# A decoder layer on eight cores: cross keys grouped 512 + 1,089 instead of 1,024 + 577, with the first shift on GpSimd

### What is the reference?

```python
x = x + self_attn(layernorm(x))                      # 8 heads, causal, 256 tokens
q = layernorm(x) @ Wq + bq                           # cross attention, one head of 128
k, v = ctx @ Wk + bk, ctx @ Wv + bv                  # ctx: 1,601 keys x 64 for each sequence
x = x + softmax(q @ k.T) @ v
x = x + ffn(layernorm(x))                            # 8 experts (top 2) and a shared one, exact gelu
# ffn's output is divided by its largest magnitude in the row
```

### What does the change do?

The early group becomes step 0 alone (keys 0 to 511); steps 1 and 2 (1,089 keys) form the late group. The first shift is worked out by GpSimd in one instruction from step 0's maximum and `q_bias`; its `pow` for column 3 of `rstd` comes after it. VectorE takes the three maxima one after the other and then makes the late shift in two instructions. The second exponential now waits for the late shift. On TensorE, the sum over tiles 0 to 3 goes where two filling matmuls stood, ahead of the wait for the third exponential; the sum over tiles 4 to 7 goes to the late bank. The order of the two scalars in the denominator changes with the groups.

```diff
@@ GpSimd
             rstd_of(2)
+            pool.wait_ge(bias_ready, 1)
+            pool.wait_ge(max0_ready, 1)
+            g.tensor_scalar(shift[:, 0:1], nmax2[:, 0:1], q_bias[:, 0:1], q_bias[:, 0:1], ALU.subtract, ALU.add
+                            ).then_inc(early_ready, 1)
             rstd_of(3)
@@ TensorE
             pe.wait_ge(cprobs_ready, 2)
             turn_run(1)
-            fill(FILL_COPY, 6, 256, start=False)
+            sum_run(0, early_bank, (0, 1), (2, 3)).then_inc(mixed_filled, 1)
             pe.wait_ge(cprobs_ready, 3)
             turn_run(2)
             turn_run(3)
-            sum_run(0, early_bank, (0, 1), ())
-            sum_run(1, early_bank, (), (6, 7)).then_inc(mixed_filled, 1)
+            sum_run(1, late_bank, (4, 5), ())
             pe.wait_ge(crden_ready, 1)
             for n in range(2):
                 last = tr(crden_bank[:, n * P:(n + 1) * P], crden[:, n:n + 1].to_broadcast([P, P]), ident[:])
             last.then_inc(crden_turned, 1)
-            sum_run(2, late_bank, (8, 9), ())
+            sum_run(2, late_bank, (), ())
             sum_run(3, late_bank, (), (KT - 2, KT - 1)).then_inc(mixed_filled, 1)
@@ ScalarE
             act.wait_ge(early_ready, 1)
             exp_keys(0, cprobs[:, 0:2 * T], even[:, T:3 * T], 0)
-            exp_keys(1, cprobs[:, 2 * T:4 * T], even[:, 5 * T:7 * T], 0)
-            act.wait_ge(low_ready, 1)
-            exp_keys(2, cprobs[:, EARLY:NK], late_scores, 1)
+            act.wait_ge(late_ready, 1)
+            exp_keys(1, cprobs[:, 2 * T:4 * T], even[:, 5 * T:7 * T], 1)
+            exp_keys(2, cprobs[:, SECOND:NK], late_scores, 1)
@@ VectorE
-            q_bk = q_bias[:]
-            step_max(0, even[:, T:3 * T])
-            link(step_max(1, even[:, 5 * T:7 * T]))
-            link(d.scalar_tensor_tensor(out=low[:, 0:1], in0=nmax2[:, 0:1], scalar=nmax2[:, 1:2], in1=q_bk,
-                                        op0=ALU.min, op1=ALU.subtract))
-            d.tensor_tensor(shift[:, 0:1], low[:, 0:1], q_bk, ALU.add).then_inc(early_ready, 1)
+            step_max(0, even[:, T:3 * T]).then_inc(max0_ready, 1)
+            step_max(1, even[:, 5 * T:7 * T])
             link(step_max(2, late_scores))
-            link(d.scalar_tensor_tensor(out=low[:, 1:2], in0=nmax2[:, 2:3], scalar=q_bk, in1=low[:, 0:1],
-                                        op0=ALU.subtract, op1=ALU.min))
-            d.tensor_tensor(shift[:, 1:2], low[:, 1:2], q_bk, ALU.add).then_inc(low_ready, 1)
+            dve.wait_ge(max0_ready, 1)
+            link(d.scalar_tensor_tensor(out=low[:, 0:1], in0=nmax2[:, 0:1], scalar=nmax2[:, 1:2], in1=nmax2[:, 2:3],
+                                        op0=ALU.min, op1=ALU.min))
+            d.tensor_scalar(shift[:, 1:2], low[:, 0:1], q_bias[:, 0:1], q_bias[:, 0:1], ALU.subtract, ALU.add
+                            ).then_inc(late_ready, 1)
...
-            link(d.scalar_tensor_tensor(out=total[:, 0:1], in0=cden[:, 0:1], scalar=cden[:, 1:2], in1=rescale[:],
-                                        op0=ALU.add, op1=ALU.mult))
+            link(d.scalar_tensor_tensor(out=total[:, 0:1], in0=cden[:, 0:1], scalar=rescale[:], in1=cden[:, 1:2],
+                                        op0=ALU.mult, op1=ALU.add))
```

More of the change, by code:

```diff
@@ L31 @@
 ORDER = (0, 2, 4, 6, 1, 3, 5, 7)
-EARLY = 1024
+SECOND = 1024
 STEPS = [((0, 256, 0, 0), (256, 512, 0, 1)),
-         ((512, 768, 256, 2), (768, EARLY, 256, 3)),
-         ((EARLY, 1313, 512, 4), (1313, NK, 512, 5))]
+         ((512, 768, 256, 2), (768, SECOND, 256, 3)),
+         ((SECOND, 1313, 512, 4), (1313, NK, 512, 5))]
 HALF = [[(lo, hi) for lo, hi, _, _ in parts] for parts in zip(*STEPS)]
@@ L148, in decoder_half @@
         raw, qx, q_bias = sb("raw", [P, P + 1]), sb("qx", [P, P]), sb("q_bias", [P, 1])
-        nmax2, low, shift = sb("nmax2", [P, 3]), sb("low", [P, 2]), sb("shift", [P, 2])
+        nmax2, low, shift = sb("nmax2", [P, 3]), sb("low", [P, 1]), sb("shift", [P, 2])
         cprobs, cprobsT = sb("cprobs", [P, NK]), sb("cprobsT", [P, KT, P])
@@ L190, in decoder_half @@
         rstd_turned = sem("rstd_turned")
-        cscore_filled, early_ready, low_ready = sem("cscore_filled"), sem("early_ready"), sem("low_ready")
+        cscore_filled, early_ready, late_ready = sem("cscore_filled"), sem("early_ready"), sem("late_ready")
+        max0_ready = sem("max0_ready")
         cprobs_ready, cprobs_turned = sem("cprobs_ready"), sem("cprobs_turned")
@@ L225, in decoder_half @@
         late_width = STEPS[2][0][1] - STEPS[2][0][0]
-        late_scores = odd[:, BANK - late_width:BANK - late_width + NK - EARLY]
+        late_scores = odd[:, BANK - late_width:BANK - late_width + NK - SECOND]
         def tile_rows(j):
```

### Where does the old version spend its time?

One profiled execution on the slowest core, in us unless ns is written; L12 is line 12 of the kernel. 1 busy time (PEld: TensorE's weight loads), 2 busy tenths in 40 slices (PEclk: granted clock), 3 DMA queues, 4 the chain that ended last, 5 costly groups with the idle time before them and its releaser, 6 DMA issues.

```text
span 47.7 us, 1069 instructions; the slowest of 8 cores (47.3 to 47.7 us)
## 1 busy us (share of the span) xinstructions
PE 43.2 (91%) x388; PEld 37.2 (78%) x388; DVE 25.6 (54%) x84; ACT 26.2 (55%) x89; POOL 7.0 (15%) x25
## 2 busy tenths in 40 slices
PE   1999999999999996999999999999999999999400
PEld 1989988559946665868886789999999999999200
DVE  1008525499870223696971412892688995277430
ACT  0935426499958142019764941399999947620000
POOL 5652860000000040000000031019200000000000
PEclk9999999999999999999999999999999999999999
DMA  0370799999999998999979200000000000000001
GB/s 0 93 237 2 179 333 367 271 208 309 289 320 309 333 330 289 320 361 368 277 223 273 72 4 0 7 0 0 0 0 0 0 0 0 14 0 0 0 0 55
DMA packets 1733, 6.96 MB, mean 146 GB/s; under 512 B 320, under 2 KB 832, under 8 KB 1344
## 3 DMA queue, kind: packets, MB, share of 16 engines
q1 hardware_dynamic: 1440, 6.43, 43.9%
q10 hardware_dynamic: 288, 0.46, 3.3%
HBM read 6.83 MB, written 0.07 MB: 145 GB/s over the span
## 4 chain that ended last, share of the span: by engine, by line
PE 90%; DVE 3%; issue 1%; ACT 1%
PE even L522 18%; PE odd L535 17%; PE odd L320 8%; PE even L430 5%; PE even L379 4%; PE even L477 4%; PE odd L391 3%; PE even L469 3%; PE odd L430 2%; PE odd L483 2%; PE even L329 2%; PE odd L469 2%; PE even L361 1%; PE odd L361 1%; PE odd L323 1%; PE odd L335 1%
## 5 line engine op out<-in xcount | busy, mean ns | idle before, releaser
L535 PE MATMUL odd<-expert_in,hid 128*128 128x128 f32 x72 | 9.0, 275 | 0.0
L535 PEld LDWEIGHTS odd<-expert_in,hid 128*128 128x128 f32 x72 | 8.5, 192 | 0.0
L651 ACT ACTIVATE hid<-even,ffn_in 128x128 f32<-128x128 f32 x24 | 6.5, 368 | 1.3 <-PE even L522 1.3
L522 PE MATMUL even<-x3T,expert_in 128*128 128x128 f32 x48 | 6.4, 277 | 0.0
L320 PE MATMUL odd<-zeros 128*128 128x128 bf16 x41 | 5.1, 286 | 1.0 <-DVE zeros L666 1.0
L522 PEld LDWEIGHTS even<-x3T,expert_in 128*128 128x128 f32 x48 | 5.8, 192 | 0.0
L275 POOL TENSOR_TENSOR rstd<-var_eps,minus_half 128x1 f32<-128x1 f32 x4 | 2.2, 550 | 21.9 <-ACT squares L566 20.7
L320 PEld LDWEIGHTS odd<-zeros 128*128 128x128 bf16 x41 | 4.2, 134 | 1.2 <-DVE zeros L666 1.0
L651 ACT ACTIVATE hid<-pre,ffn_in 128x128 f32<-128x128 f32 x12 | 3.6, 388 | 0.8 <-DVE pre L772 0.8
L808 DVE SCALAR_TENSOR_TENSOR acc<-odd,mix,acc 128x128 f32<-128x128 f32 x8 | 2.8, 351 | 2.0 <-PE odd L535 1.9
L522 PE MATMUL even<-x3cT,expert_in 128*128 128x128 f32 x24 | 3.0, 278 | 0.0
(11 more groups left out here) (194 smaller groups left out, 79.8 us busy)
## 6 DMA issues: line engine op xcount, KB each, us to landing
expert_in<-expert_w SPq DMA_DIRECT2D x3, 1536.0 KB, 14.9
down_b_in<-down_b SPq DMA_DIRECT2D x1, 576.0 KB, 21.2
crows<-ctx_rows SPq DMA_DIRECT2D x1, 416.0 KB, 5.6
cT<-ctxT SPq DMA_DIRECT2D x1, 400.5 KB, 4.6
cross_in<-cross_pack ACTq DMA_DIRECT2D x1, 257.5 KB, 4.0
key_in<-key_pack ACTq DMA_DIRECT2D x1, 194.0 KB, 3.0
x_in<-x_pack SPq DMA_DIRECT2D x1, 128.0 KB, 2.8
wv_in<-w_v SPq DMA_DIRECT2D x1, 64.0 KB, 2.8
```

The costliest lines, as they stand in the source:

```text
L522: last = mm(up_bank[e % 4][:, i * P:(i + 1) * P], up_in(e, i), x3cT[:] if e < UNSCALED else x3T[:], start=True, stop=True)
L535: last = mm(b, hid[:, e % 4, i, :], down_in(e, i), start=(i == 0), stop=(e < E and i == IT - 1))
L651: a.activation(hid[:, e % 4, i, :], pre[:, e, i, :] if e < UNSCALED else up_bank[e % 4][:, i * P:(i + 1) * P], ACT.Gelu, bias=ff("up_b")[: ...
```

### What were the times without the change?

| | |
|---|---|
| time, median of 3 runs | 49.57 us (49.45 to 49.61) |
| the profiled execution's own time | 49.47 us |
| its span | 47.7 us (cores 47.3 to 47.7) |
| TensorE matmul | 43.2 us busy (91%) |
| ScalarE / VectorE / GpSimd busy | 26.2 / 25.6 / 7.0 us |
| granted TensorE clock | 0.991 to 1.000 on the cores |
| chain that ended last | PE 90%, DVE 3%, issue 1%, ACT 1% |
| GpSimd's power of one column (L275) | 4 times, mean 550 ns |
| ScalarE's exponentials of 512 keys (L615) | 2 times, mean 682 ns, idle before them 3.0 us, released by the VectorE shift (L737) |

### What was predicted before the run?

The prediction took TensorE to bound this stretch: 23.40 us plus 0.51, 0.70 and 0.51 us put the reciprocals' turn at about 25.13 instead of 25.18 us. That gain of 0.05 us from 49.57 us gave 49.52 us, range 49.30 to 49.76 us.

### What happened to the run time?

Change in run time: +0.49%.

The kernel after takes 49.75 us (49.71 to 49.88, 7 runs) against 49.50 us (49.24 to 49.61, 7 runs) for the kernel before: ratio 1.0049, 95% interval 1.0032 to 1.0067.

What follows compares the result with a forecast made beforehand.

Steps and rivals of the forecast that it cites:

- within 0.3%: Whole kernel: time within 0.3% of the kernel before, chance 0.51, against faster 0.29 and slower 0.20.
- GpSimd's shift is early enough, and an earlier first exponential frees nothing: First exponential: even a 550 ns GpSimd instruction from 20.15 us beats the old 21.24 us start; eight fills before the turns stay.
- The late shift delays the second exponential by 0.17 us: Late shift there at about 22.08 us, after the third maximum and two VectorE instructions; second exponential 0.17 us behind its 21.92 us.
- Turns of 1 end at about 23.40 us: TensorE's turns of tiles 4 to 7: end at about 23.40 us, the start of the sum to the reciprocals' turn.
- 0.51 us for the moved products, 0.70 us for the last turns and 0.51 us for the other products after them: TensorE after the turns of tiles 4 to 7: each four products take half of 1.02 us, the turns between 0.70 us.
- The strongest way to the other side: a late copy or late reciprocals, 49.77 us: VectorE's copy of tiles 0 to 3 or slipped reciprocals end late, products wait, kernel 0.2 us slower; slower had chance 0.20.
- 25.13 us: Reciprocals turned on TensorE at about 25.13 us instead of 25.18 us, with nothing changed from there to the experts.

### Why was the prediction wrong?

The forecast was 49.52 us, 0.05 us below a kernel of 49.57 us, in a range of 49.30 to 49.76 us, with "within 0.3%" as the likeliest case. The measured change is 0.5% to the slow side (ratio 1.0049, interval 1.0032 to 1.0067). The time of 49.75 us lies just inside the range; the direction is not the one forecast.

**The main cause.** The second exponential now waits for a shift that needs all three maxima, where before it needed two. It starts 3.51 us behind the first scores' products with `qx`, from which both traces are counted (18.65 us in the trace before, 18.72 us in the trace after), against 3.27 us before, and TensorE's turns follow it 0.25 us later (4.34 against 4.09 us). With the new grouping alone, the four moved products put back where they were, the kernel took the same 49.75 us. With the third maximum taken out of the shift, and all else as in the changed kernel, it took 49.47 us, 0.9996 of the kernel before (0.9968 to 1.0024): the loss is gone. With the products put back as well it took 49.04 us, 0.9896 of the kernel before (0.9879 to 0.9914).

**Why the products, moved ahead, gave nothing back.** They fill a stretch in which TensorE had two fills and a wait, so they look free. But each change between turns (weights of 128 columns) and products (64 columns) leaves the weight loads idle for 0.17 us, and splitting one run of eight tiles into two runs of four makes four such changes out of two. The four moved products and the turns in front of them take 0.59 us each from start to start; eight products in one run took 1.02 us, two runs of four take 1.17 us, and the turns of tiles 4 to 7 take 0.59 us instead of 0.49 us. That is 0.15 and 0.10 us, 0.25 us of new cost, against 0.23 us of fills and wait saved. From the turns' start to the reciprocals' turn it is 2.46 us after and 2.44 us before. When all products were made 128 columns wide, with the same waits in the same order, all four gaps vanished, and moving the products ahead then did gain: 2.82 us for this stretch in the changed kernel against 3.11 us in the kernel before, where they stand in their old place. In the kernel before, the same move alone, with products of 64 columns, even lost 0.25 us (49.72 against 49.47 us), as the products there also had to wait for VectorE's copy of their tiles. The Trainium skill states in "TensorEngine Tiling (Array Packing)", Key Properties, that changing the tiling mode, and not merely the tile, drains TensorE. The traces agree in what they show of it: weight loads idle for 0.17 us at each change of width, and no gap between neighbouring products that go to different halves of the array.

Point by point:

- *GpSimd's shift is early enough, and an earlier first exponential frees nothing.* Right as to the shift and nearly so as to the rest. The shift took 0.38 us, the first exponential started 0.48 us earlier, counted from the `qx` products, and ScalarE then idled for 0.62 us. But the turns of tiles 0 to 3 had waited for that exponential before, and started 0.17 us earlier (3.25 against 3.42 us), and the copy of these tiles 0.23 us earlier. That, with the later turns of tiles 4 to 7, is why the moved products found their tiles ready.
- *The late shift delays the second exponential by 0.17 us.* The mechanism was right, the size too small: 0.24 us. (The forecast's own terms, 20.8 us and 0.75 us and twice 0.25 us, make 22.05 us and not the 22.08 us that it wrote for the late shift.) The two small VectorE instructions took 0.22 and 0.27 us with 0.02 to 0.03 us ahead of each and behind the last, and the third maximum 0.76 us.
- *"Turns of 1 end at about 23.40 us", that is, the turns of tiles 4 to 7.* This is the step that failed first. 23.40 us is where those turns ended in the chain of the kernel before; the slip that had just been worked out was not added. With it the sum would have started from 23.57 us. Measured were 23.72 us, or 23.65 us less the 0.07 us by which the trace after lies later from the `qx` products on.
- *0.51 us for the moved products, 0.70 us for the last turns and 0.51 us for the other products after them.* The second failed term. The products were taken as half of a run of eight, which had cost 1.02 us with its switches; in the chain were measured 0.59, 0.69 and 0.59 us, 0.15 us more, the price of splitting the run of eight, as the chain counts it.
- *The strongest way to the other side: a late copy or late reciprocals, 49.77 us.* The time is nearly that, the mechanism is not. In the changed kernel the copy of tiles 0 to 3 was done in time, and the reciprocals, at 25.16 us, were there before TensorE came to them at 25.52 us.

The missed terms add up: 0.17 us of slip left out, 0.08 us by which it was too small, and 0.15 us of switches are 0.40 us. Taken in one frame, the end of the products in the chain, the forecast was 25.13 us (its terms make 25.12 us) against 25.25 us before, a gain of 0.12 us; measured was a loss of 0.27 us, which is 0.39 us away. The forecast had set the 25.13 us of the chain beside 25.18 us of the timeline, two views that are 0.07 us apart, and so wrote a gain of 0.05 us.

### What carries over to other kernels?

Splitting a softmax so that its first part starts sooner did not pay here, because the second part started later: look which exponential TensorE really waits for, and price the maxima that its shift needs. Work moved into a wait is not free where it changes the width of TensorE's weights; count the switches, and keep products of one width together. Splitting the run gained 0.29 us where all widths were equal and nothing where they were not. And once a delay is found, add it to every time that was read from the old trace.

### What did the runs show of the hardware?

- A change between float32 matmuls with 128 and with 64 columns of weights leaves the weight loads idle for 0.17 us, in both directions. It lengthens TensorE's stream by 0.10 to 0.15 us: turns of four tiles took 0.59 us in front of 64-column products and 0.49 us in front of wide ones, turns of five tiles 0.70 and 0.55 us. A semaphore wait that is already satisfied, between two runs of the same width, showed no gap.
- Products with 64 columns of weights, laid alternately into the two halves of the array, cost 0.11 us a tile; with 128 columns they cost 0.22 us, and the wide form, with as many instructions, made the kernels 0.7 and 1.0 us slower. The Trainium skill, in "TensorE: Matmul & The Clock Gate", Part 3: Packing small matmuls, tells of matmuls in different parts of the array that run at the same time. The two prices fit that, but do not show it alone, as a product's weight load of 64 columns also took 137 ns and one of 128 columns 192 ns.
- On one value a partition, GpSimd's TENSOR_SCALAR took 0.38 us and VectorE's 0.27 us, while VectorE's TENSOR_TENSOR took 0.16 us. The last instruction of the late shift, 0.16 us before, is thus 0.11 us longer in its new form.
